# Adding the causal mask of the exps on VectorE instead of TensorE

**Trace summary.** One profiled execution on the slowest core, in us unless ns is written; L12 is line 12 of the kernel. 1 busy time (PEld: TensorE's weight loads), 2 busy tenths in 40 slices (PEclk: granted clock), 3 DMA queues, 4 the chain that ended last, 5 costly groups with the idle time before them and its releaser, 6 DMA issues.

```text
span 1432.0 us, 24943 instructions
## 1 busy us (share of the span) xinstructions
PE 1312.6 (92%) x8744; PEld 642.3 (45%) x8744; DVE 1019.6 (71%) x3156; ACT 824.7 (58%) x1234; POOL 335.0 (23%) x307
## 2 busy tenths in 40 slices
PE   3589989999999999999999999999999999999946
PEld 2224334444554445444554435544454445544525
DVE  4588768777778778867777767877687778778302
ACT  2217656566547575566557575566666575556721
POOL 5300330125101350026201350015301260010112
PEclk9759989999999999999999999999999999999977
DMA  3772186607762185616763086614765086421240
GB/s 90 132 148 47 48 162 125 114 31 126 153 141 87 49 161 123 145 31 118 139 150 101 31 162 138 128 48 91 140 144 117 18 166 144 108 60 17 84 80 30
DMA packets 99469, 147.75 MB, mean 103 GB/s; under 512 B 17608, under 2 KB 53896, under 8 KB 99344
## 3 DMA queue, kind: packets, MB, share of 16 engines
q1 hardware_dynamic: 99344, 146.15, 47.6%
HBM read 102.31 MB, written 34.62 MB: 96 GB/s over the span
## 4 chain that ended last, share of the span: by engine, by line
PE 69%; DVE 16%; ACT 6%; issue 4%; DMA 3%; POOL 1%; SPq 1%; ACTq 0%; DVEq 0%; POOLq 0%
PE u L1110 15%; PE sm L1077 15%; PE st L1094 12%; DVE sm L807 6%; PE sm L1019 4%; PE sm L1055 4%; PE sm L1040 4%; PE sm L1060 3%; PE st L1092 3%; DVE mx L811 3%; PE sm L1016 2%; ACT xn L680 2%; ACT prob L703 2%; PE sm L1012 2%; PE sm L1023 2%
## 5 line engine op out<-in xcount | busy, mean ns | idle before, releaser
L703 ACT ACTIVATE prob<-st 128x1024 f32<-128x1024 f32 (+3 forms) x768 | 584.8, 811 | 336.6 <-PE st L1094 333.4
L807 DVE CUSTOM_DVE_ANT_0 sm<-sm,mask_qk 128x128 f32<-128x128 f32 (+3 forms) x1024 | 480.7, 513 | 171.5 <-PE sm L1077 166.7
L1077 PE MATMUL sm<-ks,qs 96*128 96x512 bf16 (+3 forms) x1536 | 451.9, 338 | 32.3 <-DMA ks<-parts_scratch 13.2
L1094 PE MATMUL st<-qs,ks 99*128 99x512 bf16 (+3 forms) x1536 | 408.4, 328 | 1.8 <-ACT prob L703 1.1
L811 DVE TENSOR_REDUCE mx<-sm 128x1 f32<-128x512 f32 x512 | 333.4, 685 | 55.2 <-PE sm L1077 52.7
L1110 PE MATMUL u<-prob,vs 128*32 128x512 f32 (+3 forms) x3072 | 328.7, 501 | 8.7 <-ACT us L691 8.3
L1077 PEld LDWEIGHTS sm<-ks,qs 96*128 96x128 bf16 x1536 | 139.7, 98 | 301.0 <-issue 86.8
L1092 PE MATMUL st<-mask_kq,ident_b 128*128 128x128 bf16 x1024 | 205.6, 221 | 14.0 <-DMA qs<-mrow 8.4
L1094 PEld LDWEIGHTS st<-qs,ks 99*128 99x128 bf16 x1536 | 148.4, 99 | 121.2 <-ACT prob L703 20.2
L580 POOL TENSOR_TENSOR rstd<-var,half 128x8 f32<-128x8 f32 x16 | 26.3, 1643 | 618.8 <-DVE var L792 618.8
L807 DVE DVE_READ_ACCUMULATOR2_ANT mx<- 128x1 f32 x1024 | 142.4, 139 | 0.1
(11 more groups left out here) (124 smaller groups left out, 1040.8 us busy)
## 6 DMA issues: line engine op xcount, KB each, us to landing
parts_scratch<-parts SPq DMA_DIRECT2D x32, 768.0 KB, 6.5
qs<-parts_scratch SPq DMA_DIRECT2D x192, 128.0 KB, 4.7
ks<-parts_scratch SPq DMA_DIRECT2D x192, 128.0 KB, 7.2
w<-L_ffn_W_dram SPq DMA_DIRECT2D x16, 1024.0 KB, 5.4
xa<-L_attn_x_dram SPq DMA_DIRECT2D x8, 1024.0 KB, 5.7
uc<-us SPq DMA_DIRECT2D x128, 64.0 KB, 2.4
w<-L_attn_x_dram SPq DMA_DIRECT2D x8, 1024.0 KB, 6.2
w<-inv_scratch SPq DMA_DIRECT2D x16, 512.0 KB
```

The source lines that it names most:

```text
L703: nc.scalar.activation(prob[:, n % 2, 2 * pair:2 * pair + 2, q0:NQ], st[:, pair, :, q0:NQ], ACT.Exp, scale=SCALE).then_inc(s["exped"], 1)
L807: last = nc.vector.tensor_tensor_reduce(out=scores, in0=scores, in1=mask_qk[:, NQ - w:NQ], scale=1.0, scalar=LOWEST, op0=ALU.add, op1=ALU. ...
L1077: last = mm(bank[:, j * w:(j + 1) * w], qs[0:ROWS, h, qb * P:(qb + 1) * P], ks[0:ROWS, h, k0:k0 + w], start=True, stop=True)
L1094: last = mm(st[:, pair, j, q0:NQ], ks[:, h, kb * P:(kb + 1) * P], qs[:, h, qh * NQ + q0:(qh + 1) * NQ], start=not diagonal, stop=True, ski ...
```

**Starting point.**

- time, median of 3 runs: 1432.26 us
- profiled execution, its time / its span: 1433.82 us / 1432.0 us
- TensorE busy: 1312.6 us (92%)
- VectorE busy: 1019.6 us (71%)
- ScalarE busy: 824.7 us (58%)
- GpSimd busy: 335.0 us (23%)
- share of the chain that ended last: TensorE 69%, VectorE 16%, ScalarE 6%

**Computes.**

```python
scores = jnp.einsum('bqhd,bkhd->bhqk', Q, K) / math.sqrt(D_K)
causal = jnp.tril(jnp.ones((Sx, Sx), dtype=bool))
scores = jnp.where(causal, scores, -jnp.inf)
attn = jax.nn.softmax(scores, axis=-1)
out = jnp.einsum('bhqk,bkhd->bqhd', attn, V).reshape(Bx, Sx, N_HEADS * D_K)
```

**Patch.** The matmul of the mask is left out. After the scores of a pair of heads, VectorE adds the mask to the 128 columns on the diagonal of both heads, in place in PSUM, and the exp of that pair waits for this addition. In VectorE's order the first addition stands before a slot's maxima, and the second behind the first of them. The function that spreads the maxima counts the masks as VectorE's work.

```diff
-        attention = GH * (width + diagonal * P) + 4 * width
+        attention = GH * width + 4 * width
...
-        vector = sum(task.get(entry[0], 0) for _, entry in slot_tasks[slot % NSL])
+        vector = sum(task.get(entry[0], 0) for _, entry in slot_tasks[slot % NSL]) + 1000 * diagonal
...
-                        act.wait_ge(s["scores"], step * 2 + pair + 1)
+                        if on_diagonal(n):
+                            act.wait_ge(s["scores_masked"], masked_upto(step, pair))
+                        else:
+                            act.wait_ge(s["scores"], step * 2 + pair + 1)
...
+            def mask_scores(b, slot, pair):
+
+                n = slot % NST
+                if not on_diagonal(n):
+                    return
+                qh, kb = steps[n]
+                q0 = kb * P - qh * NQ
+                block = st[:, pair, :, q0:q0 + P]
+                dve.wait_ge(s["scores"], (b * NSL + slot) * 2 + pair + 1)
+                nc.vector.tensor_tensor(block, block, mask_kq[:].rearrange("p (o q) -> p o q", o=1).broadcast_to([P, 2, P]),
+                                        ALU.add).then_inc(s["scores_masked"], 1)
+
...
-                    for m in maxima[:before_tasks(maxima)]:
+                    mask_scores(b, slot, 0)
+                    for m in maxima[:1]:
+                        maximum(b, *m)
+                    mask_scores(b, slot, 1)
+                    for m in maxima[1:before_tasks(maxima)]:
                         maximum(b, *m)
...
-                    diagonal = kb // QB == qh
-                    if diagonal:
-                        mm(st[:, pair, j, q0:q0 + P], ident_b[:], mask_kq[:],
-                           start=True, stop=False, skip_group_check=True)
                     last = mm(st[:, pair, j, q0:NQ], ks[:, h, kb * P:(kb + 1) * P],
-                              qs[:, h, qh * NQ + q0:(qh + 1) * NQ], start=not diagonal, stop=True,
-                              skip_group_check=True)
+                              qs[:, h, qh * NQ + q0:(qh + 1) * NQ], start=True, stop=True)
```

More of the change, by code:

```diff
@@ L68, in build, with on_diagonal, masked_upto @@
     NST = len(steps)
+    def on_diagonal(n):
+        qh, kb = steps[n]
+        return kb // QB == qh
+    def masked_upto(step, pair):
+        rounds, n = divmod(step, NST)
+        return 2 * (rounds * sum(map(on_diagonal, range(NST))) + sum(map(on_diagonal, range(n)))) + pair + 1
     NSL = G * NST
@@ L307, in build @@
                  "scratch_ready scalar_took vector_took max_scores max_taken m_final m_split_step m_loaded "
-                 "scores exped probs_used u_taken sums_loaded inv_ready inv_stored inv_loaded "
+                 "scores scores_masked exped probs_used u_taken sums_loaded inv_ready inv_stored inv_loaded "
                  "attn_normed wo_gated x1_biased bias_summed bias_ready out_stored").split()
```

**Effect.** Slower: a run takes 6.5% more time than it did.

The changed kernel takes 1526.09 us (median of 4 runs, 1524.23 to 1529.63) against 1433.11 us beside it: a ratio of 1.0653, 95% interval 1.063 to 1.0676. It is 93 us slower.

The account below looks back on a forecast made before the run. TensorE was taken to set the pace; 58 us saved on mask matmuls against some 70 us of new waits, making the stretch 1280 us, 8 more than before, plus a few for the tighter loop: 1443 us, range 1398 to 1484.

Parts of the forecast that it names:

- slower the likeliest by a little: Chances given for the whole kernel: slower 0.52, faster 0.40, within 0.2% 0.08.
- What bounds the kernel: Between 98 and 1370 us TensorE sets the pace, busy for 1230.7 of 1272 us; VectorE is busy for 947.5.
- All of them 58 us: Taking 1024 mask matmuls off TensorE, each worth about 0.057 us, saves 58 us; alone, the kernel would end near 1374 us.
- VectorE's added work: 512 additions of 128 x 256 elements at 424 ns, 217 us in all, bring VectorE to 1165 us in the stretch.
- VectorE can be kept busy for about 91% of the stretch: VectorE's 1165 us of work between 98 us and the stretch's end, over 0.91, makes 1280 us, 8 us more than before.
- The mechanism: In diagonal slots late additions hold back exps, these the next scores, and late maxima three banks; TensorE waits, 0.27 us each.
- the ring: Ring of three banks that late maxima on VectorE hold, so TensorE waits; no size of its own given.
- some 70 us: New waits in 256 slots, 0.27 us each, which give back the 58 us saved on TensorE.
- The new schedule moves maxima out of the 256 diagonal slots, which saves part of it: Moving maxima to ordinary slots saves part of TensorE's new waits; no size of its own given.

**Why the prediction was wrong.**

The prediction was 1443 us (1398 to 1484), with slower the likeliest by a little. The direction held. The loss was 93 us where 11 were forecast, outside the range. What was taken off TensorE was worth less than forecast (23 us for 58), and what was put on VectorE cost more (118 us for 70); both errors point the same way.

The main cause is that the work added to VectorE makes it late with what TensorE needs next, first the maxima and then, through the exps, the scores' banks, although VectorE has idle time in the sum. With the mask left out on both engines and the maxima spread as in the changed kernel, the kernel took 1432.8 us. With 512 reductions of 411 ns at the places of the additions, for which no other engine waited, it took 1489.1 us, 56 us more. With the real additions, for which the exps wait, it took 1526.1 us, a further 37 us. With the exps waiting for a mere signal at the same places in VectorE's order it took 1434.5 us. So the wait costs 2 us alone and 37 us with VectorE's work. Not all of the 37 us need be the wait: VectorE is busy for 14 us more with the additions than with the reductions (1110.5 against 1096.6 us in the attention stretch), by an estimate worth 5 us at the rate of 56 us for 151 us of busy time, and the lower clock, told below, accounts for some 3 us. With the 23 us that the mask matmuls were worth and the 24 us that the new spread cost before VectorE had any additions, the sum is -23 + 24 + 56 + 37 = 94 us, against 93 measured.

Point by point:

- **What bounds the kernel: half right.** TensorE was busy for 1231 of 1272 us of the attention stretch, and the prediction took that for the kernel's pace. With the mask left out on both engines and the old spread, its busy time fell by 50 us, and the time by 23 us only, since TensorE's idle time rose by 22 us.
- **"All of them 58 us" (1024 mask matmuls that start 0.057 us apart): a term that was mis-sized.** The spacing was a fair price of TensorE's time (50 us of busy time in 1024 matmuls is 0.049 us each). As time of the kernel the matmuls were worth 23 us.
- **VectorE's added work: right for one addition, too large in the sum.** Forecast were 424 ns for one, measured 440 ns. But the prediction added up 512 whole durations, 217 us, where VectorE's busy time in the attention stretch rose by 163 us, to 1110.5 us and not 1165, since the records of successive instructions overlap. For the matmuls the prediction had allowed for such an overlap. This error made the forecast longer, not shorter: 1110.5 / 0.91 would have been 1220 us.
- **"VectorE can be kept busy for about 91% of the stretch", from which the prediction had a stretch of 1280 us: the step that failed.** It was busy for 81% (1110.5 of 1364 us). The estimate treated VectorE as a store of work to be packed into its idle time. But an addition can start only once the scores are there, must then wait for whatever stands before it in VectorE's order, and its result is wanted within the same slot, as the scores of a pair have one buffer. At 804 us of the changed kernel the scores were ready, VectorE had 2 us of maxima and statistics of the slot before ahead of the additions, and TensorE stood for 2.31 us. Such a stop costs VectorE time as well: at 808.59 us, behind it, VectorE had been idle for 0.98 us before a maximum whose tile TensorE had not finished.
- **The mechanism was named, its size was not.** The prediction said that late additions hold back exps and scores, and late maxima the ring. The runs show both. When reductions were added on VectorE with no other engine waiting for them, the time that TensorE stood idle for VectorE grew from 30 to 66 us. With the real additions, for which the exps wait, that time was 35 us, and TensorE stood idle for exps for 85 us, where it was 13 us with the reductions. The prediction priced the new waits at "some 70 us"; against the kernel without any mask and with the old spread they and the spread come to 118 us (1526.1 - 1408.5).
- **"The new schedule moves maxima out of the 256 diagonal slots, which saves part of it": not in the balance, and without the additions the opposite.** With no mask on either engine the new spread was 24 us slower than the old (1432.8 against 1408.5 us). The profiled executions, in the mean of the six middle sequences, show where: with slots counted up to their multiplication by V, the 16 ordinary slots of a sequence are 6.0 us longer (55.5 to 61.4) and the 32 diagonal ones 2.7 us shorter (104.9 to 102.2); counted from it, the ordinary ones are 3.0 us longer and the diagonal ones 0.3. Either way it is 3.3 us a sequence, and 8 x 3.3 is 26 us. The additions with their wait cost 109 us at the old spread (1517.3 - 1408.5) and 93 us at the new (1526.1 - 1432.8), so the new spread does spare the additions some 16 us, but it costs 24. In the changed kernel, going back to the old spread gave 1517.3 us, 9 us less, with intervals that overlap.
- **What the prediction left out: the clock.** The granted clock was 1.00 in a slot of this kind before (712.0 to 713.8 us). In the changed kernel it was 0.50, the lower level, in the 4.7 us that followed the stop of 2.31 us. In the attention stretch the clock fell 11 times against 6 before, each time shortly after TensorE had stood; TensorE stood for 1 us or more 31 times against 8, so not every stop was followed by a fall. Over the whole span the mean is 0.952 against 0.961: (1 - 0.952) x 1524 is 73 us of TensorE's full speed, (1 - 0.961) x 1432 is 56 us. With the reductions in place of the additions it is 0.953, or 70 us. So by an estimate from these means the clock takes at most some 17 us of the 93, and 3 of the 37 that the real additions cost beyond the reductions. No run held the clock at one level, so this share is not shown apart.

**What to carry to other kernels.**

The idle share of the engine that receives work did not tell here what the move costs. What counted was whether that engine was free at the moment the data were ready, and how soon somebody waited for the result. Here one PSUM buffer for each pair and a queue served in order left about one slot, and an addition of 0.44 us for each pair of heads, in place of two mask matmuls worth some 0.06 us each, cost 93 us together with the new spread of the maxima. Whether a second buffer or other places in VectorE's order would pay was not tried. When such a move is planned, price the two sides apart: leave the work out on both engines for the greatest gain (here 23 us), and run it on the new engine with no other engine waiting for it for the least cost (here 56 us).

**What was not expected of the hardware.**

An addition of two SBUF operands, 128 x 256 in float32, took 422 ns in the median but up to 2.4 us while GpSimd worked on two-operand instructions of its own. The timeline of a run in which VectorE did 512 such additions at the places of the real ones, with no other engine waiting for them:

```profile
163.59 1.16 POOL L379 TENSOR_TENSOR up_r<-up_f,parts 128x512 f32<-128x512 f32 x1 [1.00 <-ACT parts L672]
...
163.69 1.34 DVE L934 TENSOR_TENSOR spare<-ident,mask_kq 128x256 f32<-128x256 f32 x1
```

VectorE's addition begins while GpSimd's is under way and lasts 1.34 us, three times its median. It ends 0.28 us after GpSimd's (165.03 against 164.75 us). The same holds for all 63 additions of this run that lasted 565 ns or more: each began while GpSimd had an instruction under way and ended 0.28 us after that one. The other 449 lasted at most 427 ns; 21 of them began during a GpSimd instruction too, 7 during one of 8 columns and 14 within the last 0.1 us of one. The additions with one operand in PSUM, in the changed kernel, lasted 409 to 468 ns throughout, and reductions of one SBUF operand of 128 x 256, put in place of the additions in another run, 396 to 422 ns. The Trainium skill, "GPSIMD Engine Reference", section "Key points", says that GpSimd shares its SBUF interfaces with VectorE and contends with instructions that have two SBUF inputs; these rows agree. With the additions of two SBUF operands the kernel took 1506.8 us, with the reductions 1489.1 us.
